# Small-head attention on four-head array tiles, gating by GpSimd and a moved cumulation in a fused attention and expert block

## What was changed

In attention B the queries keep no zeros: each head's score product runs on its own strip of 32 rows of the array, after one product that writes the mask of both halves (`mask3`) into the bank. Values are multiplied for two pairs, four heads on four 32-column tiles, in one stage; four buffers of probabilities replace two. ScalarE copies all keys at once and the queries in two parts; VectorE copies none. GpSimd multiplies the raw output of attention A with the gate in three parts, and VectorE scales the product with the root afterwards. The cumulation of the gate logarithms moves from the end of a period to the start of the next; GpSimd splits the sums and takes one expert split from VectorE. Gelu results get buffers of their own. The four lists are put in a new order, in which all units of keys and queries come ahead of attention A's pairs and most of them behind attention B's scores; below, of these lists only the new ones are shown, and small changes of buffers and semaphores are left out.

```diff
@@ -42,14 +42,14 @@
 
 
 
-WORK = ([("A", "k00"), ("A", "k01"), ("A", "k10"), ("A", "k11"), ("B", "kpT"), ("B", "qpT")]
+WORK = ([("A", "cum"), ("A", "k00"), ("A", "k01"), ("A", "k10"), ("A", "k11"), ("B", "kpT"), ("B", "qpT")]
...
+           ("B", "route"), ("B", "e1a"), ("B", "e1b"), ("X", "v00"), ("X", "v01")])
+
+SPARE = [("A", "q00"), ("E", "e2a"), ("B", "attn_out"), ("E", "e3a"), ("E", "e2b"), ("B", "hT"), ("B", "qkv0"), ("B", "qkv1"),
+         ("A", "q01"), ("A", "q10"), ("A", "q11"), ("E", "e0"), ("X", "v10"), ("X", "v11")]
 ATTENTION = [("B", f"B{p}") for p in range(PAIRS)] + [("A", f"A{p}") for p in range(PAIRS)]
...
-        mask = sb("mask", [P, P], BF16)
+        mask3 = sb("mask3", [P, 3 * P], BF16)
+        mask = mask3[:, 0:P]
...
         vs = sb("vs", [P, TT, H, DH + 1])
-        probs = [sb(f"probs{i}", [P, 2, 3 * P]) for i in range(2)]
-        fz, fneg, fe, fd, fr, fw, fw2, fq, fmin, fl = (sb(f"f{i}", [P, TT, H]) for i in range(10))
+        probs = [sb(f"probs{i}", [P, 2, 3 * P]) for i in range(4)]
+        fz, fneg, fe, fw, fq, fmin, fl = (sb(f"f{i}", [P, TT, H]) for i in range(7))
+        fd, fr, fw2 = fz, fneg, fe
...
 
+            def split_cum(seg):
+                pool.wait_ge(*used(seg, "cum"))
+                pool.wait_ge(cum_stored.sem, seg.of(cum_stored, 0))
+                pool.tensor_copy(c_parts[:, 0, :], c_res[:]).then_inc(cum_split.sem, 1)
+                pool.wait_ge(cum_split.sem, seg.of(cum_split, 1))
+                pool.tensor_tensor(c_res[:], c_res[:], c_parts[:, 0, :], ALU.subtract).then_inc(cum_split.sem, 1)
+                pool.wait_ge(cum_split.sem, seg.of(cum_split, 2))
+                pool.tensor_copy(c_parts[:, 1, :], c_res[:]).then_inc(cum_split.sem, 1)
+                pool.wait_ge(cum_split.sem, seg.of(cum_split, 3))
+                pool.tensor_tensor(c_res[:], c_res[:], c_parts[:, 1, :], ALU.subtract).then_inc(cum_split.sem, 1)
+                pool.wait_ge(cum_split.sem, seg.of(cum_split, 4))
+                pool.tensor_copy(c_parts[:, 2, :], c_res[:]).then_inc(cum_split.sem, 1)
+
+            def swiglu_lo(seg):
+                pool.wait_ge(*used(segments[seg.n - 1], "e1b"))
+                pool.wait_ge(h1_hi.sem, seg.at("E", h1_hi, 1))
...
 
-            def norm_o(seg):
-
-                pool.wait_ge(o_scale.sem, seg.of(o_scale, o_scale.per))
-                for t in range(TT):
-                    pool.tensor_tensor(y[:, t].rearrange("p (h d) -> p h d", d=DH), o_sb[:, t, :, 0:DH],
-                                       r_o[:, t].unsqueeze(2).broadcast_to([P, H, DH]), ALU.mult)\
-                        .then_inc(o_normed.sem, 1)
+            def gate_o(seg, part):
+
+                first, end = O_PARTS[part]
+                hh = slice(2 * first, 2 * end)
+                if part == 0:
+                    wait_used(pool, seg, ["g10", "g11"])
+                    pool.wait_ge(*used(seg, "kT3"))
+                pool.wait_ge(o_copied.sem, seg.of(o_copied, end))
+                num, gate = o_sb[:, :, hh, 0:DH], gs.rearrange("p t (h d) -> p t h d", d=DH)[:, :, hh, :]
+                pool.tensor_tensor(y.rearrange("p t (h d) -> p t h d", d=DH)[:, :, hh, :], num, gate, ALU.mult)\
+                    .then_inc(o_gated.sem, 1)
 
...
-            def copy_first_k(seg):
-                kturned, _ = turned_pads(seg, "kpT")
-                act.activation(kTb[:, 0], kturned[:, 0], ACT.Copy).then_inc(k_spread.sem, 1)
-
-            def copy_first_q(seg):
-                qturned, _ = turned_pads(seg, "qpT")
-                for r in range(4):
-                    rows = slice(r * SLOT, (r + 1) * SLOT)
-                    act.activation(qTb[rows, 0, r, :], qturned[rows, 0], ACT.Copy).then_inc(q_spread.sem, 1)
-
-            def copy_other_pads(seg):
-                kturned, kslot = turned_pads(seg, "kpT")
-                act.activation(kTb[:, 1:4].rearrange("p j t -> p (j t)"), kturned[:, 1:4].rearrange("p j t -> p (j t)"),
-                               ACT.Copy).then_inc(work_freed[kslot], 1)
-                qturned, qslot = turned_pads(seg, "qpT")
-                for r in range(2):
-                    rows = slice(r * SLOT, (r + 1) * SLOT)
-                    act.activation(qTb[rows, 1:4, r, :], qturned[rows, 1:4], ACT.Copy).then_inc(q_spread.sem, 1)
+            def copy_k_pads(seg):
+                kturned, slot = turned_pads(seg, "kpT")
+                act.activation(kTb[:].rearrange("p j t -> p (j t)"), kturned.rearrange("p j t -> p (j t)"), ACT.Copy)\
+                   .then_inc(work_freed[slot], 1)
+
+            def copy_q_pads(seg):
+                qturned, slot = turned_pads(seg, "qpT")
+                act.activation(qTb[:, 0], qturned[:, 0], ACT.Copy).then_inc(q_spread.sem, 1)
+                act.activation(qTb[:, 1:4].rearrange("p j t -> p (j t)"), qturned[:, 1:4].rearrange("p j t -> p (j t)"),
+                               ACT.Copy).then_inc(work_freed[slot], 1)
 
             def copy_aT(seg):
...
+            run(act, project_q("q00"), gelu_of("e2a", h2a), tanh_kg_of("k00"), tanh_kg_of("k01"), gelu_of("e3a", h3a),
+                gelu_of("e2b", h2b), ("B", copy_hT), tanh_kg_of("k10"), copy_qk(0), copy_qk(1), copy_v(0), copy_v(1),
+                project_q("q01"), tanh_kg_of("k11"), project_q("q10"), project_q("q11"), gelu_of("e0", h0),
+                gelu_of("e3b", h3b), gelu_of("e2c", h2c), ("B", fetch_exp), ("B", copy_k_pads), ("B", copy_q_pads),
+                attend_b(0, 1, 2, 3, 4, 5), turn("kT", k_turned, 0), turn("qT", q_turned, 0), attend_b(6, 7),
+                turn("kT", k_turned, 1), ("B", lambda s: copy_outT_b(s, 0)),
+                turn("qT", q_turned, 1), turn("kT", k_turned, 2), turn("qT", q_turned, 2), ("B", lambda s: copy_outT_b(s, 1)),
+                turn("kT", k_turned, 3), turn("qT", q_turned, 3), attend_a(0, 1), ("B", copy_aT), attend_a(2, 3),
+                tanh_kg_of("g00"), tanh_kg_of("g01"), ("B", keep_head),
                 attend_a(4), tanh_kg_of("g10"), tanh_kg_of("g11"), attend_a(5), ("X", copy_xT), attend_a(6),
                 ("X", gate), ("B", copy_xfT), attend_a(7), ("B", tanh_e1), ("B", route), ("B", hi_e1), ("B", keep),
-                v_unit(0), v_unit(1), v_unit(2), v_unit(3), ("A", turned_y), ("B", fetch_gelu))
+                v_unit(0), v_unit(1), v_unit(2), ("A", turned_y), v_unit(3), ("B", fetch_gelu))
 
...
 
-            def gate_o(seg):
-                wait_used(dve, seg, ["g10", "g11"])
+            def scale_o(seg):
+                dve.wait_ge(o_gated.sem, seg.of(o_gated, 3))
+                dve.wait_ge(o_scale.sem, seg.of(o_scale, o_scale.per))
                 for t in range(TT):
-                    dve.wait_ge(o_normed.sem, seg.of(o_normed, t + 1))
-                    dve.tensor_tensor(y[:, t], y[:, t], gs[:, t], ALU.mult).then_inc(y_ready.sem, 1)
+                    rows_of_y = y[:, t].rearrange("p (h d) -> p h d", d=DH)
+                    dve.tensor_tensor(rows_of_y, rows_of_y, r_o[:, t].unsqueeze(2).broadcast_to([P, H, DH]), ALU.mult)\
+                        .then_inc(y_ready.sem, 1)
...
+            run(dve, ("A", take_cum), gelu_lo("e2a", h2a), silu_kg("k00"), sum_qk("q", 0, 0), ("B", stats_of_o),
+                sum_qk("k", 0, 0), ("B", layernorm_o), ("B", stats_of_b), silu_kg("k01"), ("B", layernorm_b),
+                gelu_lo("e3a", h3a), ("B", split_hT), gelu_lo("e2b", h2b), silu_kg("k10"), sum_qk("k", 0, 1), ("B", root_b),
+                sum_qk("q", 0, 1), silu_kg("k11"), ("B", pads), sum_qk("k", 1, 0), sum_qk("q", 1, 0), sum_qk("q", 1, 1),
+                sum_qk("k", 1, 1), ("A", root_qk), ("A", lambda s: scale_qk(s, 0)), turn("kT", k_turned, 0),
+                turn("qT", q_turned, 0), ("A", lambda s: scale_qk(s, 1)), turn("kT", k_turned, 1), turn("qT", q_turned, 1),
+                gelu_lo("e0", h0), turn("kT", k_turned, 2), turn("qT", q_turned, 2),
+                turn("kT", k_turned, 3), turn("qT", q_turned, 3), gelu_lo("e3b", h3b), ("B", outputs_b), gelu_lo("e2c", h2c),
+                ("E", route_weights), copy(0), ("X", stats_x), copy(1), ("E", lambda s: mix(s, (0, 1, 2, 3))),
+                ("E", stats_of_out), ("B", first_norm), copy(2), ("E", finish), ("B", residual_b), ("X", layernorm_x),
+                silu_kg("g00"), silu_kg("g01"), copy(3),
+                ("B", normalize_b), silu_kg("g10"), silu_kg("g11"), copy(4), ("X", split_xT), copy(5),
                 ("X", gates), ("B", split_xfT), ("A", lambda s: sum_o(s, 0)), copy(6), ("B", route), ("B", swiglu),
-                ("A", lambda s: sum_o(s, 1)), copy(7), ("A", lambda s: sum_o(s, 2)), ("A", root_o), silu_v(0),
-                silu_v(1), ("A", gate_o), silu_v(2), ("X", gates_log), silu_v(3), ("X", take_cum),
-                ("A", split_y), ("X", split_cum))
+                ("A", lambda s: sum_o(s, 1)), copy(7), ("X", gates_log_first), ("A", lambda s: sum_o(s, 2)), ("A", root_o),
```

(117 more changed lines are left out.)

156 lines of the change are left out of this document (44 added, 112 removed), and 1 row of the table WORK.

## The computation

```python
# attention A, per block, after a layernorm
q = group_rmsnorm(x @ Wq, qnw, 16); k = group_rmsnorm(short_conv(x @ Wk), knw, 16); v = short_conv(x @ Wv)
cum = cumsum(log_sigmoid(x @ Wf + bf), axis=1)
scores = q @ k.T * scale + (cum[t] - cum[s])          # causal, 16 heads of 64
out = softmax(scores) @ v
out = out / rms(out) * onw * (g * sigmoid(g))         # g = x @ Wg
x1 = x + layernorm(out @ Wo)
# block F, after a layernorm
q = rms(h @ wq.T); k = rms(h @ wk.T); v = h @ wv.T    # 16 heads of 8
ao = softmax(causal(q @ k.T * 8 ** -0.5)) @ v @ wo.T
x2 = z + ao
xf = rms(x2); moe = sum of wts[e] * expert[e](xf) for the best 2 of 4 experts
out = x1 + layernorm(x2 + moe)
```

## Baseline

| | before |
|---|---|
| time, median of 3 | 3123.05 us (3121.09 to 3125.72) |
| profiled execution, its own time | 3120.72 us |
| span of the profiled execution | 3118.9 us |
| TensorE (PE) busy | 2644.0 us, 85% |
| VectorE (DVE) busy | 2330.7 us, 75% |
| ScalarE (ACT) busy | 1577.5 us, 51% |
| GpSimd (POOL) busy | 1087.1 us, 35% |
| mean granted TensorE clock | 0.955 |

### Profiler output for the unedited kernel

The page is one execution under the profiler, slowest core; times in us unless marked ns, Lnnn a source line. Parts: engine busy times, 40 slices in busy tenths (PEclk is TensorE's granted clock), DMA queues, the critical chain, the costliest instruction groups (busy, mean ns, idle before and its releaser), DMA issues. The chain is left out here.

```text
span 3118.9 us, 58754 instructions
## 1 busy us (share of the span) xinstructions
PE 2644.0 (85%) x21376; PEld 1780.3 (57%) x21376; DVE 2330.7 (75%) x6178; ACT 1577.5 (51%) x2880; POOL 1087.1 (35%) x1536
## 2 busy tenths in 40 slices
PE   0688898888898888889888889888888988888965
PEld 0455666655566665566665556666556666555653
DVE  5577777778777778777777877777877777787764
ACT  0245445555545555544555554555554455555443
POOL 3233333333243333333333324333333333332430
PEclk9899999999999999999999999999999999999987
DMA  3110111111011111111111101111101111110110
GB/s 116 45 46 23 30 48 43 48 48 44 13 44 46 45 47 46 26 28 48 43 48 48 44 11 45 46 45 48 46 25 30 48 43 48 48 42 14 43 43 4
DMA packets 125111, 128.36 MB, mean 41 GB/s; under 512 B 30485, under 2 KB 111769, under 8 KB 124569
## 3 DMA queue, kind: packets, MB, share of 16 engines
q1 hardware_dynamic: 100248, 74.22, 8.7%
q0 software_dynamic: 24576, 50.38, 6.2%
HBM read 18.85 MB, written 4.98 MB: 8 GB/s over the span
## 5 line engine op out<-in xcount | busy, mean ns | idle before, releaser
L605 POOL TENSOR_TENSOR o_sb<-arena 128x512 f32<-128x512 f32 x128 | 156.1, 1219 | 498.5 <-DVE arena L1078 498.5
L774 ACT ACTIVATE probs<-scores 128x768 f32<-128x768 f32 x256 | 207.1, 809 | 218.7 <-PE scores L1530 218.7
L734 ACT ACTIVATE tanh_a<-work 128x512 f32<-128x512 f32 x256 | 152.7, 597 | 304.6 <-PE work L1454 301.3
L1454 PE MATMUL work<-w_k,xh 128*128 128x512 f16 x1024 | 304.5, 379 | 0.0
L1646 PE MATMUL pv<-probs,vb 128*32 128x256 f32 (+1 forms) x2048 | 256.4, 379 | 52.6 <-ACT probs L777 52.5
L1528 PE MATMUL scores<-arena 128*128 128x256 f16 (+1 forms) x1024 | 240.3, 246 | 0.0
L1529 PE MATMUL scores<-q,k 70*128 70x256 f16 (+3 forms) x1024 | 227.4, 247 | 0.0
L1078 DVE SCALAR_TENSOR_TENSOR arena<-tanh_a,work 128x512 f32<-128x512 f32 x256 | 172.4, 683 | 61.3 <-ACT tanh_a L734 58.9
L777 ACT ACTIVATE probs<-scores 128x768 f32<-128x768 f32 x256 | 204.4, 811 | 22.2 <-PE scores L1627 21.8
L1646 PEld LDWEIGHTS pv<-probs,vb 128*32 128x32 f32 x2048 | 110.4, 121 | 180.3 <-issue 141.5
L1505 PE MATMUL work<-ident,arena 128*128 128x128 f32 x1024 | 179.9, 309 | 32.6 <-DVE arena L1128 19.1
(11 more groups left out here) (332 smaller groups left out, 7455.6 us busy)
## 6 DMA issues: line engine op xcount, KB each, us to landing
arena<-arena SPq DMA_DIRECT2D x512, 64.0 KB, 2.5
arena<-o_sb POOLq DMA_DIRECT2D x512, 64.0 KB, 2.3
k<-arena SPq DMA_DIRECT2D x256, 64.0 KB, 2.5
q<-o_sb POOLq DMA_DIRECT2D x256, 64.0 KB, 2.3
x_load<-in_L_attn_x SPq DMA_DIRECT2D x32, 128.0 KB, 2.1
x_keep<-in_L_attn_x SPq DMA_DIRECT2D x32, 128.0 KB, 2.1
out<-x_keep SPq DMA_DIRECT2D x32, 128.0 KB, 1.8
arena<-in_L_attn_kconv_w SPq DMA_DIRECT2D x1, 2048.0 KB
```

The costliest lines, as they stand in the source:

```text
L774: act.activation(probs[slot][:], src, ACT.Exp).then_inc(scores_read[slot], 1)
L1454: last = pe.matmul(out_ap, lhs(a, j), rhs(b, j), start=start and n == 0, stop=stop and n == total - 1)
```

## Expected

TensorE's nearly back-to-back work and a few waits were taken to set the end. Savings of 3.0, 0.5, 1.5 and 0.5 us less 0.5 gave 5.0 us per block, 160 us over 32 blocks: 2963 us, range 2890 to 3045.

## On the chip

New time over old: 1.0548, so slower.

The changed kernel takes 3292.94 us (median, 3291.14 to 3302.20) beside 3124.14 us of the kernel before in the same measurement: a ratio of 1.0548, 95% interval 1.0526 to 1.0569. It is slower by 169 us, where 160 us less were forecast. The profiled execution took 3302.2 us.

A forecast was written before the change was run, and what follows sets the result against it.

The forecast's parts named there:

- Four heads on four column tiles: Attention B's values: if four column tiles overlap as two do, two pairs share one 0.8 us step, 3.0 us less.
- The scores on 32-row strips: Attention B's scores: a pair's columns fall from 1280 to 1152 if two strips overlap; 0.06 us per pair, 0.5 us less.
- The wait for the cumulation: Gate logarithms: cumulation moved behind the next block's first query projection, logarithms begun earlier; 1.5 of 1.9 us gone.
- Splitting y's gating: Gating of attention A's output: splitting it lets the transposes of y start earlier, perhaps 0.5 us.
- The wait for the spread keys and queries: Ahead of attention B's scores: stays near 2 us, since the whole key copy and the exponential table come first.
- the wait of 1.71 us for the first probabilities: Attention B: part of this TensorE wait may come once more, taken as 0.5 us lost.
- the sum itself: Whole block: 3.0 + 0.5 + 1.5 + 0.5 - 0.5 = 5.0 us saved, 160 us over 32 blocks.
- what is given back: Attention B's stage: ScalarE's exponentials and the copies of turned units come to limit it, 0.5 us lost.
- the first values ran at 1.50 instead of 0.84 us after a wait: Attention B's first values: this slower run after the waits stays, so no gain was counted.
- The strongest way to the other side: Attention B: no further overlap, longer copies add 2.5 us wait and low clock, 1.5 saved; about 3155 us; slower given 0.09.

The follow-up runs named there:

- the kernel with both edits: Changed kernel with the old order of down projections, mixing and attention B's output, plus the fourth copy and GpSimd's gating moved later: 3209.95 us, ratio 1.0273.

## Looking back

### Why the prediction was wrong

The change made the kernel slower, 3292.9 us instead of the 2963 forecast, because its new order of stages gave TensorE new waits, and TensorE's granted clock fell to its lower level behind them. In the mean of the blocks between 300 and 3000 us, the stage from attention A's gate projections to its values projections grew from 16.2 to 22.5 us, and its clock fell from 1.00 to 0.78. The longest new wait is the one ahead of the gate projections: the experts' down projections and attention B's output moved one pair of attention A later, so the residual that frees the bank comes late, and the wait grew from 0.5 to 2.6 us. Two runs show it from both sides. That order alone, put into the kernel before, costs 106 us (3227.6 beside 3121.3 us), where the whole change costs 169. And the changed kernel with useless score products issued in that wait, so that TensorE does not stand still, is 78 us faster than without them (3215.3 us): the wait ends where it did, and the granted clock of the stage behind is 0.91 instead of 0.78.

The account of a block, in the averages of the profiled spans: 5.7 us more. Waits, summed over the trace from 300 to 3000 us, grew by 2.9 us per block (359 us in 27.5 blocks, 297 in 29.2). The clock not granted is 0.104 of 98.1 us after and 0.045 of 92.46 before, 6.0 us more; that is an upper estimate, as it counts standstill too. So by this estimate the work itself, at the full clock, fell by some 3.2 us, and this is hidden by nearly three times as much. The rows of attention B give 2.5 of it, 3.0 less for the values and 0.5 more for the scores, where 3.5 less were forecast for both.

Point by point:

- Four heads on four column tiles were to save 3.0 us per block, and did: 0.79 us for four heads where two took 0.77. The Trainium skill, "TensorEngine Tiling (Array Packing)", section "Tiling Modes", lists four tiles for a division of the array into 128 rows by 32 columns; the trace agrees.
- The scores on 32-row strips were to save 0.06 us per pair, and cost 0.06: 0.70 instead of 0.64 us. With the strips two side by side, the columns are as forecast, 1152 instead of 1280. What the forecast left out is the change between the whole array and the strips, twice per pair. At the 0.11 us that 256 columns take in the kernel before, the two mask products would take 0.33 us and the strips, two side by side, 0.17; they take 0.43 and 0.27, some 0.1 us more at each change. This is an estimate from these rows; no run took the change of division alone.
- The wait for the cumulation was to lose 1.5 of 1.9 us; its line has left the list of waits. This was right. Splitting y's gating was to bring 0.5 us at y's turning; that wait fell from 14.7 us in the trace before to 7.7, or 0.2 us per block.
- The wait for the spread keys and queries was to stay near 2 us, because the whole key copy and the table of the exponential now come first. It grew to 3.0 us: the table's load takes 1.28 us, the copy of all keys 1.01 where the copy of the first keys had taken 0.39; the first queries went down from 1.56 to 0.38. On the other side, the wait of 1.71 us for the first probabilities, of which 0.5 us were to come once more, is gone from the list of waits: before, the table was loaded behind the first scores.
- The step that failed is the sum itself: it named 0.5 us as what is given back, within attention B's stage, and put new waits and a lower clock in the other stages at nothing. The two stages that its savings were to come from mainly, attention B's and the one that held the wait for the cumulation, fell by 4.2 us together in the mean; the other three grew by 10.8. The largest loss, 6.3 us, lies between the gate and the values projections, where the prediction looked at no row. It had the moved down projections and mixing in the new lists before it and did not follow that chain to the bank that it frees.
- The second error is the price of a wait. The prediction read that the first values ran at 1.50 instead of 0.84 us after a wait, and wrote that this stays. It was a price that a new wait can bring again. The Trainium skill, "TensorE: Matmul & The Clock Gate", section "HAM oscillation — how this bites in real kernels", describes a loop in which waits for DMA lower the clock anew in each pass; here the waits are for VectorE, and the trace agrees in that the clock of that stage lay below 1.00 in every one of 26 blocks. A wait of 2 us more priced with as much again in slower products, 4 us per block, would by estimate have brought the sum from 5.0 to about 1.0 us.
- The strongest way to the other side had the right mechanism, longer waits and low clock, but in attention B's stage and with tiles that do not overlap; its 3155 us was still 138 us short.

The other part lies in the same stage: GpSimd's squaring of attention A's output now runs beside VectorE's normalization, two instructions of 0.28 us that together took 2.11 us and ended 0.3 us after the squaring. Two waits of TensorE, 1.20 and 1.36 us, follow from it, and behind them the clock is low a second time. With the gating and one copy moved behind, the normalization took 0.28 us a piece again and the stage 17.9 instead of 22.5 us. The kernel was only 35 us faster (3257.7 us), because the turning of y, the gated output of attention A, then waited 2.9 us. The Trainium skill, "Advanced Engine Details and Errata", section "VectorE Performance Modes", says that VectorE's second port is shared with GpSimd, and that GpSimd's instructions and VectorE's two-port instructions block each other; the 2.11 us agree with it. With this move and the order of the down projections, the mixing and attention B's output put back as well, the stage took 16.23 us in 20 of 27 blocks, as in the kernel before, and the kernel 3210.0 us. Waits of 3.0, 2.9 and 2.2 us were left in it; what each costs was not separated.

Kept near the full clock, the changed kernel is level with the one before: with useless products also in the 3.0 us wait ahead of attention B's scores it took 3107.3 us at a mean clock of 0.982, 14 us less, and 92.1 us a block in the mean, as much as the kernel before. So even then the 5.0 us per block did not show. What the change is worth by itself stays open, as the kernel before has a low clock in attention B's stage too (0.83), and it was not tried with the same filling. Putting the down projections and the mixing back alone gave only 55 us (3237.7), since the wait stayed at 2.2 us behind another chain on GpSimd; so how much of the third stage a clean return to the old order gives is not settled. Nor was the wait for the spread shortened by itself.

### What to carry to other kernels

Where TensorE is nearly dense, price a new wait at its length plus what the products behind it lose at the lower clock: here 2.1 us more of wait, given to the kernel before by the new order alone, cost 3.3 us per block. When engine lists are reordered, follow each moved result to the bank or buffer that it frees and compare the slack before and after, in all stages and not only where the arithmetic changes; look too at which instructions of VectorE and GpSimd come to run side by side. Products of no use in a wait are a quick way to tell a clock loss from a dependency.

### What the runs showed of the hardware

- Extra work made the kernel faster: 24 score products per block in one wait gave 78 us, 14 mask products in a second wait another 108 us (3215.3 to 3107.3 us), with the mean granted clock at 0.896, 0.938 and 0.982.
- A wait of the same length did not always lower the clock. With 2.17 us ahead of the gate projections, the stage behind had a clock of 1.00 in 20 of 27 blocks of the kernel with both edits, and of 0.72 to 0.91 in all 26 blocks of the kernel with only the order of the down projections, the mixing and attention B's output put back. With 2.6 us it had 0.90 in all 27 blocks of the kernel before with the new order, and 0.72 to 0.91 in the changed one. So a wait's length alone does not tell its price; what else counts was not separated.
- One of two VectorE instructions of 0.28 us took up to 1.9 us when GpSimd's squaring of 1.9 us ran beside it.
- A product of 256 columns was followed after 0.11 us by one of the same division of the array, and after 0.21 us by one on column tiles.
